# Batch 0's step sizes completed ahead of batch 3's gates in the first stage of a two-layer kernel

**Profiler page.** The page is one execution under the profiler, slowest core; times in us unless marked ns, Lnnn a source line. Parts: engine busy times, 40 slices in busy tenths (PEclk is TensorE's granted clock), DMA queues, the critical chain, the costliest instruction groups (busy, mean ns, idle before and its releaser), DMA issues. The chain is left out here.

```text
span 604.9 us, 8015 instructions
## 1 busy us (share of the span) xinstructions
PE 530.4 (88%) x2728; PEld 233.8 (39%) x2728; DVE 472.8 (78%) x737; ACT 331.5 (55%) x489; POOL 293.0 (48%) x256
## 2 busy tenths in 40 slices
PE   3999128999999999999999988979989999989985
PEld 1533012333233323333233323545555555555543
DVE  6385718999899998999899993845778888878831
ACT  2546729665565647665565502621136666757663
POOL 2000006889798987999798983454650000000000
PEclk9899558999999999999999999988999999999999
DMA  8221592353444435243432204979334234343100
GB/s 271 95 73 38 196 338 64 108 183 115 146 140 139 156 116 173 76 163 121 155 120 104 69 18 115 207 148 186 106 107 82 60 65 89 55 86 67 32 22 18
DMA packets 49515, 69.93 MB, mean 116 GB/s; under 512 B 5195, under 2 KB 26723, under 8 KB 49091
## 3 DMA queue, kind: packets, MB, share of 16 engines
q1 hardware_dynamic: 49315, 69.33, 40.4%
q0 software_dynamic: 160, 0.10, 0.1%
HBM read 57.09 MB, written 11.93 MB: 114 GB/s over the span
## 5 line engine op out<-in xcount | busy, mean ns | idle before, releaser
L770 POOL TENSOR_TENSOR hC<-h,c_rep 128x1024 f32<-128x1024 f32 x64 | 150.9, 2357 | 99.9 <-DVE h L753 98.4
L753 DVE TENSOR_TENSOR_SCAN h<-dA,bank 128x1024 f32<-128x1024 f32 x64 | 146.3, 2286 | 2.1
L1449 DVE TENSOR_REDUCE rowmax<-bank 128x1 f32<-128x384 f32 (+3 forms) x176 | 104.9, 636 | 24.8 <-PE bank L1084 24.1
L671 ACT ACTIVATE dA<-delta_rep,A 128x512 f32<-128x512 f32 (+1 forms) x128 | 81.7, 710 | 27.5 <-DVE h L753 27.3
L776 POOL TENSOR_TENSOR weighted<-hidden,w_rep 128x512 f32<-128x512 f32 x64 | 81.3, 1270 | 18.0 <-PE bank L610 17.0
L1316 ACT ACTIVATE probs<-bank 128x896 f32<-128x896 f32 x64 | 58.9, 921 | 44.9 <-PE bank L1127 44.9
L681 ACT ACTIVATE silu_g<-bank 128x512 f32<-128x512 f32 x68 | 39.9, 597 | 75.9 <-PE bank L588 75.5
L745 DVE TENSOR_TENSOR bank<-du_rep,bank 128x1024 f32<-128x1024 f32 x64 | 78.1, 1221 | 2.0 <-issue 2.0
L597 PE MATMUL bank<-xnP,gate_v 128*128 128x512 f32 x128 | 69.3, 623 | 6.7 <-DVE hidden L733 6.1
L973 POOL COPY v_aug<-v_all 128x32 f32<-128x32 f32 x64 | 10.5, 209 | 127.6 <-PE bank L1144 127.6
L610 PE MATMUL bank<-weighted,down 128*128 128x512 f32 x128 | 68.5, 618 | 0.0
(11 more groups left out here) (172 smaller groups left out, 735.2 us busy)
## 6 DMA issues: line engine op xcount, KB each, us to landing
w_rep<-comb_dram SPq DMA_DIRECT2D x64, 256.0 KB, 3.1
delta_rep<-delta_dram SPq DMA_DIRECT2D x32, 256.0 KB, 3.9
du_rep<-du_dram SPq DMA_DIRECT2D x32, 256.0 KB, 3.4
c_rep<-c_dram SPq DMA_DIRECT2D x16, 256.0 KB, 3.3
q_rows<-q_stack SPq DMA_DIRECT2D x16, 192.0 KB, 3.5
k_rows<-k_stack SPq DMA_DIRECT2D x16, 192.0 KB, 4.3
q_free<-q_stack SPq DMA_DIRECT2D x16, 192.0 KB, 5.1
delta_dram<-delta SPq DMA_DIRECT2D x3, 512.0 KB, 6.2
```

Of the source, the lines that this page charges most:

```text
L671: ins = nc.scalar.activation(dA[:, n % A_SLOTS, g, g:], delta_rep[:, r % REP_SLOTS, g, g:], ACT.Exp, scale=scale)
L753: nc.vector.tensor_tensor_scan(row(h[:, n % 2]), row(dA[:, n % A_SLOTS]), row(bank[:, DBU:DBU + 2, :]), 0.0, ALU.mult, ALU.add).then_inc(s ...
L770: nc.gpsimd.tensor_tensor(hC[:, n % C_SLOTS], h[:, n % 2], c_rep[:, q, :].unsqueeze(1).to_broadcast([P, 2, SEQ]), ALU.mult).then_inc(hC_do ...
L1449: nc.vector.reduce_max(rowmax[:, i, heads[0]:heads[-1] + 1], src, AX_X).then_inc(max_done, 1)
```

**Starting point.**

| what | us |
|---|---|
| time, median of 3 runs | 608.45 (607.41 to 609.2) |
| the profiled execution's own time | 606.81 |
| its span in the profile | 604.9 |
| TensorE busy in the span | 530.4 |
| VectorE busy | 472.8 |
| ScalarE busy | 331.5 |
| VectorE idle before the second stage's first instruction | 10.28 |

**Task.**

```
u       = silu(conv(xn @ W_in[:, :256]))
dbc     = u @ W_x                              # delta_r, B, C
delta   = softplus(dbc[:, :8] @ W_dt + b_dt)   # the step sizes
A       = -exp(A_log)
h_t     = exp(delta * A) * h_{t-1} + (delta * u) * B_t     # scan over time
y_t     = sum over states of h_t * C_t
combine = top-4 of 32 sigmoid scores, normalised
```

**Patch.** Four places are reordered. ScalarE does batch 0's exponential and logarithm, and the exponential of A, ahead of batch 3's gates, and the later batches' operations in another order. VectorE does `finish(0)` right after batch 3's convolution and then alternates `positive` and `finish`; each `finish` waits for its own `positive`. SyncE stores batch 0's rows and loads their broadcasts ahead of batch 2's C and the combine weights, and stores batch 3's C ahead of the rows of batches 1 to 3.

```diff
@@ SyncE
         store_c(1)
+        store_scan(0)
+        sp.wait_ge(delta_out[0], 16)
+        sp.wait_ge(du_out[0], 16)
+        for r in range(2):
+            load_rows(sp, T, r, "delta")
+            load_rows(sp, T, r, "du")
         store_c(2)
         sp.wait_ge(comb_ready, 1)
         sp.dma_start(T["comb_dram"], combT[:]).then_inc(comb_out, 16)
         sp.wait_ge(comb_out, 16)
         for n in range(W_SLOTS):
             load_weights(sp, T, n)
-        store_scan(0)
-        sp.wait_ge(delta_out[0], 16)
-        sp.wait_ge(du_out[0], 16)
-        for r in range(2):
-            load_rows(sp, T, r, "delta")
-            load_rows(sp, T, r, "du")
-        for b in range(1, BATCH - 1):
+        store_c(BATCH - 1)
+        for b in range(1, BATCH):
             store_scan(b)
-        store_c(BATCH - 1)
-        store_scan(BATCH - 1)
@@ ScalarE
-        for b in range(2, BATCH):
-            gates(b)
-            absolute(b - 2)
-            low_rank(b - 1)
-        L = BATCH - 1
+        gates(2)
+        absolute(0)
+        low_rank(1)
+        exponential(0)
+        act.wait_ge(small_in, 16 * n_small)
+        nc.scalar.activation(A[:], A[:], ACT.Exp).then_inc(a_ready, 1)
+        logarithm(0)
+        gates(3)
+        absolute(1)
+        low_rank(2)
         act.wait_ge(comb_turned, 1)
         nc.scalar.copy(combT[:], bank[:, COMB, :]).then_inc(comb_ready, 1)
-        for b in range(L - 1):
-            exponential(b)
-        absolute(L - 1)
-        exponential(L - 1)
-        low_rank(L)
-        act.wait_ge(small_in, 16 * n_small)
-        nc.scalar.activation(A[:], A[:], ACT.Exp).then_inc(a_ready, 1)
-        for b in range(L):
-            logarithm(b)
-        absolute(L)
-        exponential(L)
-        logarithm(L)
+        exponential(1)
+        absolute(2)
+        low_rank(3)
+        exponential(2)
+        logarithm(1)
+        logarithm(2)
+        absolute(3)
+        exponential(3)
+        logarithm(3)
@@ VectorE
+        def finish(b):
+            dve.wait_ge(zpos_done, b + 1)
+            ...
-        for b in range(3, BATCH):
-            convolve(b)
-        for b in range(1, BATCH - 1):
-            positive(b)
-        dve.wait_ge(zpos_done, BATCH - 1)
-        for b in range(BATCH - 1):
-            finish(b)
+        convolve(3)
+        finish(0)
+        positive(1)
         dve.wait_ge(a_ready, 1)
         nc.vector.tensor_scalar(A[:], A[:], -1.0, None, ALU.mult).then_inc(a_neg, 1)
-        positive(BATCH - 1)
-        dve.wait_ge(zpos_done, BATCH)
-        finish(BATCH - 1)
+        positive(2)
+        finish(1)
+        positive(3)
+        finish(2)
+        finish(3)
```

More of the change, by code:

```diff
@@ L367, in _ @@
         positive(0)
+        def finish(b):
+            dve.wait_ge(zpos_done, b + 1)
+            dve.wait_ge(softlog_ready, b + 1)
+            nc.vector.tensor_tensor(delta[b], zpos[b], delta[b], ALU.add).then_inc(delta_ready, 1)
+            dve.wait_ge(delta_ready, b + 1)
+            dve.wait_ge(u_ready, b + 1)
+            nc.vector.tensor_tensor(du[b], delta[b], u[:, b], ALU.mult).then_inc(du_ready, 1)
         nc.vector.tensor_tensor(scores[:], scores[:], hit[:, 0], ALU.mult).then_inc(route, 1)
```

**Estimate beforehand.** The prediction took SyncE's transfer queue to end the first stage: stores from 53.5 us, then broadcasts, weights, later stores and barrier, put the second stage near 78.3 instead of 86.3, 8 us gained; forecast 600.4 us, range 597.0 to 604.5.

**After the run.** The kernel now needs 1.2% less time.

The kernel with the change takes 602.28 us (median of 4 runs, 600.95 to 603.16) against 608.83 us of the kernel before (4 runs): ratio 0.9884, 95% interval 0.9855 to 0.9912. The medians differ by 6.55 us (1.1%); by the ratio it is 1.2%. The forecast was 600.4 us.

A forecast was written before the change was run, and what follows sets the result against it.

The forecast's parts named there:

- The queue ends the stage, and the engines are done long before.: End of the first stage: SyncE's queue sets it, not ScalarE or VectorE; ScalarE is done 13.7 us before the second stage.
- Batch 0's rows can be stored from about 53.5.: SyncE's first row stores: possible from about 53.5 us, some 12.5 us earlier, after VectorE's batch 3 convolution at 52.3.
- Three more table loads mostly fill idle time; the engines end within 2 us of before.: ScalarE, first stage: three added table loads, 3.8 us, mostly fill its idle time; its and VectorE's ends move within 2 us.
- The sum of the line gives a start at 78.3, 8 us gained.: SyncE's transfers from 53.5 us, summed with the barrier: the second stage starts near 78.3 instead of 86.3 us.
- The eight broadcasts of batch 0's rows: SyncE's queue after batch 0's stores: 1.6 us until they flow, 7.2 us at about 270 GB/s, ending at 66.6.
- The four broadcasts of the combine weights: SyncE's queue, behind the combine weights' store: about 5 us, ending at 72.6.
- The weights' store: SyncE's store of the combine weights, now behind the eight broadcasts of batch 0's rows: 1 us.
- The stores of batches 1 and 2: SyncE's queue, after the weights' broadcasts: 2.1 MB at 408 GB/s, 5.1 us, ending at about 77.8.
- What follows moves forward with it.: Everything after the second stage's start: moves forward along with that start's 8 us gain.
- The strongest way to the other side: First stage: added table loads and VectorE's order hold batch 0 until about 62 us, the weights' 6 us come on top: 609.5 us.

**Why the time fell by 6.55 us, and where the forecast of 600.4 us was off.**

The main cause: the first stage ends when SyncE's line of transfers has landed, and the change lets that line start about 13 us earlier, with batch 0's rows (`delta` and `delta * u`) stored from 53.10 instead of 66.15 us. It gives about half of that back, because the combine weights, formerly sent while the line had nothing else to do, now stand in it: from the landing of the last row broadcast to that of the last weight broadcast it took 6.8 us (67.36 to 74.16). The second stage starts 6.4 us earlier (79.92 against 86.29), or 6.04 us when counted from a gate ahead of the change. Both halves of the change, the compute order and the queue order, are needed. With the new ScalarE and VectorE order alone the start came 3.1 us sooner and the kernel took 606.18 us; with the new queue order alone the start came 6.4 us later and it took 616.98 us. When the weights' 1 MB of broadcasts was moved behind the stores of batches 1 and 2, on top of the change, the start came another 3.2 us sooner and the kernel took 599.88 us. So the line of transfers, and not ScalarE's or VectorE's end, set the start. In the kernels before and after the change, with either order alone, and with only batch 3's C stored ahead, the second stage began 0.46 to 0.48 us behind the last landing that SyncE waits for, wherever that lay between 79.44 and 93.09 us. With the weights' broadcasts moved it began 0.65 us behind SyncE's last issue instead, as the landings were over by then.

The forecast said, point by point:

- *The queue ends the stage, and the engines are done long before.* Shown: ScalarE still idles 7.70 us and VectorE 5.20 us before the second stage, and reordering transfers alone moved the start.
- *Batch 0's rows can be stored from about 53.5.* Measured 53.10.
- *Three more table loads mostly fill idle time; the engines end within 2 us of before.* Measured: ScalarE 72.22 against 72.57, VectorE 74.80 against 76.09. Each of the added loads took 1.28 us. The Trainium skill, "ScalarE: Activation LUTs" (section "Table sets: the hidden batching unit"), says to group functions by their table set; here the opposite order paid: with the new compute order alone, three loads more, the kernel took 2.3 us less. The loads and batch 0's work fell in part into 3.69 us in which ScalarE had waited for TensorE. The same page ("What ACT_TABLE_LOAD costs") adds about 1.38 us of drain to a load. This trace shows none: the exponential of A ended at 48.09, the load ran from 48.11 to 49.39, and the logarithm began at 49.41.
- *The sum of the line gives a start at 78.3, 8 us gained.* This is the step that missed, by the size of two terms and not in kind. Counted from ScalarE's second gate of batch 2, ahead of which nothing changed, the start is 2.0 us later than summed (36.65 against 34.7 us). The eight broadcasts of batch 0's rows were given 8.8 us from their first issue; the last of them landed 10.0 us behind it (57.36 to 67.36). The sum had the transfer itself at 7.2 us, but 2.1 MB at its 270 GB/s are 7.8, and in the kernel before the same eight had taken 10.1 us (70.42 to 80.51). The four broadcasts of the combine weights were given 5 us; from the landing of the weights' store to that of the last broadcast it took 6.1 (68.09 to 74.16), and in the kernel before 5.6 (58.31 to 63.92). The rest of the sum nearly held. The weights' store landed 0.7 us behind the last row broadcast (1 was given). The stores of batches 1 and 2 landed 1.3 us apart, the last one 5.3 us behind the weights (5.1 was given), and the second stage began 0.48 us later (0.5 was given). The last weight broadcast and the last store that SyncE waits for, in the profile after (start of the issue to one decimal, then its time to landing):

```profile
L486 SPq DMA_DIRECT2D w_rep<-comb_dram x1: 606/606/606, 70.0 to 70.0; - x1
DMA to landing us min/median/max: 4.2/4.2/4.2
...
L166 SPq DMA_DIRECT2D du_dram<-du x1: 1260/1260/1260, 73.5 to 73.5; - x1
DMA to landing us min/median/max: 5.9/5.9/5.9
```

- *What follows moves forward with it.* It did not quite. Up to the fifth scan the profile after is 6.38 us ahead, at the sixth 5.36, and it stays there to the 64th (5.38). Here are the two scans after, and behind them the same two before:

```profile
102.20 2.29 DVE L753 TENSOR_TENSOR_SCAN h<-dA,bank 128x1024 f32<-128x1024 f32 x1
...
105.31 1.28 POOL L776 TENSOR_TENSOR weighted<-hidden,w_rep 128x512 f32<-128x512 f32 x1 [2.42 <-PE bank L610]
...
106.04 0.69 DVE L733 TENSOR_TENSOR hidden<-silu_g,bank 128x512 f32<-128x512 f32 x1 [1.55 <-PE bank L597]
...
107.90 2.29 DVE L753 TENSOR_TENSOR_SCAN h<-dA,bank 128x1024 f32<-128x1024 f32 x1
```

```profile
108.58 2.29 DVE L753 TENSOR_TENSOR_SCAN h<-dA,bank 128x1024 f32<-128x1024 f32 x1
...
110.68 1.28 POOL L776 TENSOR_TENSOR weighted<-hidden,w_rep 128x512 f32<-128x512 f32 x1 [1.41 <-PE bank L610]
...
111.40 0.69 DVE L733 TENSOR_TENSOR hidden<-silu_g,bank 128x512 f32<-128x512 f32 x1 [0.54 <-PE bank L597]
...
113.26 2.29 DVE L753 TENSOR_TENSOR_SCAN h<-dA,bank 128x1024 f32<-128x1024 f32 x1
```

VectorE and GpSimd each wait 1.01 us longer for TensorE. TensorE was late because its granted clock, which had risen to full, fell again for some 3 us (see the last section). The forecast had no term for this.

The strongest way to the other side, that batch 0 would be held until about 62 us and the weights come on top (609.5 us), did not come about with the full change, but it was a real one. With the queue's order alone the rows came at 67.30, the weights came on top of them, and the kernel took 8.5 us more than before the change.

In the profiles, the start gained 6.37 us, the clock took back 1.0, and the second layer took 1.1 us more (245.1 against 244.0 us from the 64th scan to the end), which leaves the 4.3 us between the two spans. The medians differ by 6.55, with an interval that reaches down to 5.4. From one profile of each it can't be said how much of these last two terms an ordinary execution pays: the second layer's length also went from 244.6 to 245.5 us in the four other profiles, whose second layer is the same. That the time missed the forecast by only 1.9 us, with 2.0 us missed in the start and 1.0 us lost to the clock behind it, is in part luck.

**What to carry to other kernels.**

When one engine issues all transfers in order, its program is a chain like any other: ask which of its items waits with nothing behind it to send, and what else will stand in the line once that item comes early. A reorder of the compute and the reorder of the queue may be worth little or be harmful apart and pay together, so both are to be tried as one. The last wait of a stage is named after the transfer that landed last, but its price belongs to the bytes ahead of it; what the next stage does not need first can go behind what the stage's end waits for. To size such a line, take each group's time from issue to landing out of the trace before, rather than bytes over a rate: both terms that were too small here stood in it, at 10.1 and 5.6 us.

**What the runs showed of the hardware that was not expected.**

TensorE's clock can fall again soon after it has risen. The windows of the kernel after (stretch in us and its length; busy time of PE, PEld, DVE, ACT, POOL; granted clock, DMA share, GB/s; a clock of 0.50 is 1.2 GHz, 1.00 is 2.4 GHz), and then those of the kernel before at about the same distance from the stage's start:

```profile
90.00:92.00 2.00, 2.00 (x5) 0.48 (x3) 1.97 (x2) 1.78 (x2) 0.27 (x1) 1.00 0.13 39
92.00:94.00 2.00, 1.06 (x3) 0.57 (x3) 2.00 (x3) 1.99 (x5) 1.55 (x1) 0.90 0.25 92
94.00:96.00 2.00, 2.00 (x3) 0.68 (x2) 1.97 (x2) 2.00 (x5) 2.00 (x2) 0.50 0.00 0
96.00:98.00 2.00, 2.00 (x5) 0.97 (x4) 2.00 (x3) 1.98 (x3) 1.55 (x2) 0.75 0.34 114
```

```profile
98.00:100.00 2.00, 1.06 (x4) 0.38 (x3) 2.00 (x3) 1.99 (x4) 1.17 (x1) 1.00 0.47 128
100.00:102.00 2.00, 2.00 (x6) 0.86 (x5) 1.97 (x2) 2.00 (x4) 2.00 (x2) 1.00 0.00 0
```

With a stage that starts at 79.92, the clock was full by 88 and down again between about 93.5 and 97, after a stretch in which TensorE had 1.06 us of work in 2. The kernel before has the same 1.06 us at about the same place, and its clock stayed full, so that gap alone does not explain the fall. Four gate matmuls took 3.22 us while the clock was low, the same four before the change 1.88. It came in the profiles of all three kernels with the new compute order (full change, engines' order alone, weights last: 1.0 us each at the sixth scan) and in neither of the two whose second stage starts at 86 to 87 us. With the queue's order alone, starting at 93.57, the clock fell too (0.50 from 103 to 105 us), and the third scan came 0.9 us late; another 0.5 us at the sixth came at a full clock (1.00 from 113 to 123 us), and its cause is open. That an earlier or later start by itself brings the fall about fits these six profiles, one of each kernel, but was not tested. With the engines' order alone it came once more at 156 to 160 us and cost 1.6 us at the 18th scan.

A store that stands behind other transfers in the line costs its issuer a longer wait: the same 256 KB of combine weights landed 2.0 us after their issue with an empty line (the kernel before, first), and 5.0 us after it behind the row loads (the kernel after):

```profile
comb_dram<-combT SPq DMA_DIRECT2D x1, 256.0 KB, 2.0
...
comb_dram<-combT SPq DMA_DIRECT2D x1, 256.0 KB, 5.0
```

The Trainium skill, "DMA: Bandwidth & Descriptors" (section "Queues, rings and completion order"), says that on each DMA engine descriptors are consumed in ring order; the trace agrees: the store landed at 68.09, behind the last of the row broadcasts issued ahead of it (67.36).
